# A one-hot MLP on eight cores: index broadcasts of sixteen positions, w1 stored by chunk, and first loads issued by ScalarE

### Which function is being tuned?

```python
def _bn(x, g, b, m, v):
    return g * (x - m) * rsqrt(v + 1e-05) + b
oh = one_hot(z, 48).reshape(4096, 48 * 48)          # z: (4096, 48), int32
x = oh @ w1.T + b1                                  # w1: (512, 2304)
x = relu(_bn(x, g1, be1, m1, v1))
x = relu(_bn(x @ w2.T + b2, g2, be2, m2, v2))       # w2: (256, 512)
for i in range(2):
    r = x
    h = relu(_bn(x @ rw1[i].T + rb1[i], ...))       # rw1[i], rw2[i]: (256, 256)
    h = _bn(h @ rw2[i].T + rb2[i], ...)
    x = relu(h + r)
return (x @ wout.T + bout).reshape(-1)
```

### Which lines change?

The chunks become 16 positions x 8 categories, so six consecutive chunks share a group of positions and there are three index broadcasts, of 256 KB each as before. The array of w1 in HBM is stored chunk by chunk, each chunk being 256 KB in one piece, where before each of the 128 partition rows held all 18 chunks. Chunk 0 is split into pieces of 256 and 256 columns where it was 128 and 384, and its two loads are issued by ScalarE, ahead of its table load, instead of by SyncE.

```diff
-NG, CG = 8, 16
+NG, CG = 16, 8
...
-FIRST_LOADS = [slice(0, P), slice(P, HD1)]
-FIRST_LOAD_OF_BLOCK = [0] + [1] * (M1 - 1)
+FIRST_LOADS = [slice(0, 2 * P), slice(2 * P, HD1)]
+FIRST_LOAD_OF_BLOCK = [0, 0, 1, 1]
...
             def load_w1(i):
                 chunks = slice(W1_FIRST[i], W1_FIRST[i] + W1_LOADS[i])
-                sp.dma_start(w1_raw[:, chunks, :], w1_t[:, chunks, :]).then_inc(w1_in[i], 16)
+                sp.dma_start(w1_raw[:, chunks, :],
+                             w1_t[chunks, :, :].rearrange("c p f -> p c f")
+                             ).then_inc(w1_in[i], 16)
 
             load_z(0)
-            for i, cols in enumerate(FIRST_LOADS):
-                sp.dma_start(w1_raw[:, 0, cols], w1_t[:, 0, cols]).then_inc(w1_first_in[i], 16)
             for i in range(1, len(W1_LOADS)):
                 if W1_FIRST[i] % CGROUPS == 0:
                     load_z(W1_FIRST[i] // CGROUPS)
...
+            for i, cols in enumerate(FIRST_LOADS):
+                act.dma_start(w1_raw[:, 0, cols], w1_t[0, :, cols]).then_inc(w1_first_in[i], 16)
             nc.scalar.activation(table_probe[:, :], nc.const_aps.tensor(0.0, [1, 1], F32), ACT.Sqrt)
...
-        "w1_t": w1.reshape(CHUNKS, P, HD1).transpose(1, 0, 2),
+        "w1_t": w1.reshape(CHUNKS, P, HD1),
```

### What did one profiled run look like?

How to read it: one execution, slowest core, us unless ns; L and a number is a source line. 1 busy time by engine, 2 the same in 40 slices (tenths; PEclk the granted TensorE clock), 3 DMA queues, 4 the chain that set the end, 5 groups by cost and what they waited for, 6 DMA issues and landing times.

```text
span 66.3 us, 722 instructions; the slowest of 8 cores (64.2 to 66.3 us)
## 1 busy us (share of the span) xinstructions
PE 61.5 (93%) x257; PEld 47.7 (72%) x257; DVE 24.9 (38%) x59; ACT 26.4 (40%) x50; POOL 0.3 (1%) x5
## 2 busy tenths in 40 slices
PE   5974779999999999999999999999999999999970
PEld 2312637888888888888888888888888888888510
DVE  2003619856498989997400000000000055005500
ACT  5301434360908181901000264406066645762570
POOL 2000000000000000000000000000000000000000
PEclk9999856999999999999999999999999999999999
DMA  0599799999999999950000000000000000000000
GB/s 0 137 180 149 208 268 306 290 342 250 348 272 345 284 356 409 400 227 0 10 0 0 0 0 0 0 0 0 0 0 0 10 0 0 0 0 0 0 0 1
DMA packets 2745, 7.95 MB, mean 120 GB/s; under 512 B 564, under 2 KB 822, under 8 KB 2614
## 3 DMA queue, kind: packets, MB, share of 16 engines
q1 hardware_dynamic: 2742, 7.90, 40.4%
HBM read 7.90 MB, written 0.00 MB: 119 GB/s over the span
## 4 chain that ended last, share of the span: by engine, by line
PE 82%; DMA 10%; SPq 2%; ACT 2%; issue 1%
PE fc_ps L178 48%; PE fc_ps L226 16%; PE even_ps L226 10%; DMA w_raw<-w_t 10%; PE odd_ps L226 5%; SPq L152 1%; PE odd_ps L257 1%; PE fc_ps L257 1%; SPq L144 1%; ACT w_hi L279 1%; ACT y_row L314 1%
## 5 line engine op out<-in xcount | busy, mean ns | idle before, releaser
L178 PE MATMUL fc_ps<-onehot,w_hi 128*128 128x512 f32 x72 | 22.1, 407 | 2.0 <-ACT w_hi L275 0.8
L178 PE MATMUL fc_ps<-onehot,w_lo 128*128 128x512 f32 x72 | 21.7, 402 | 0.0
L178 PEld LDWEIGHTS fc_ps<-onehot,w_hi 128*128 128x128 f32 x72 | 13.9, 195 | 6.6 <-DVE onehot L326 1.5
L178 PEld LDWEIGHTS fc_ps<-onehot,w_lo 128*128 128x128 f32 x72 | 13.8, 192 | 3.1
L334 DVE TENSOR_TENSOR w_lo<-w_raw,w_hi 128x512 fp32r<-128x512 f32 (+1 forms) x21 | 12.7, 612 | 6.1 <-ACT w_hi L279 4.5
L279 ACT ACTIVATE w_hi<-w_raw 128x512 fp32r<-128x512 f32 x17 | 9.8, 624 | 11.3 <-DMA w_raw<-w_t 11.3
L386 DVE SCALAR_TENSOR_TENSOR presum<-even_ps,bn_scale,x 128x256 f32<-128x256 f32 x4 | 1.8, 485 | 25.3 <-PE even_ps L226 25.3
L326 DVE TENSOR_SCALAR onehot<-z_bc,cats 128x512 fp32r<-128x512 int32 x18 | 8.7, 482 | 3.5 <-DMA z_bc<-z_t 3.5
L265 ACT ACTIVATE h<-fc_ps,bn_shift,bn_scale 128x512 f32<-128x512 f32 x4 | 3.1, 779 | 9.0 <-PE fc_ps L178 9.0
L307 ACT ACTIVATE x<-presum,bn_shift 128x256 f32<-128x256 f32 x8 | 3.8, 508 | 4.0 <-DVE presum L386 4.0
L237 PE MATMUL odd_ps<-const-bfloat16-1.0 128*128 128x512 bf16 x9 | 3.8, 611 | 0.8 <-PEq L428 0.8
(11 more groups left out here) (34 smaller groups left out, 21.1 us busy)
## 6 DMA issues: line engine op xcount, KB each, us to landing
w_raw<-w_t SPq DMA_DIRECT2D x4, 768.0 KB, 13.7
z_bc<-z_t SPq DMA_DIRECT2D x6, 256.0 KB, 10.0
dense_w<-dense_t SPq DMA_DIRECT2D x1, 1536.0 KB, 18.2
w_raw<-w_t SPq DMA_DIRECT2D x3, 256.0 KB, 7.1
w_raw<-w_t SPq DMA_DIRECT2D x1, 512.0 KB, 8.5
w_raw<-w_t SPq DMA_DIRECT2D x1, 192.0 KB, 4.5
w_raw<-w_t SPq DMA_DIRECT2D x1, 64.0 KB, 3.4
vectors<-bn_vectors SPq DMA_DIRECT2D x1, 35.0 KB, 16.1
```

The lines of the kernel that those rows point to most:

```text
L178: return nc.tensor.matmul(fc1_ps[m][:, :], w[:, k, cols], onehot[:, k % SLOTS, :], start=first, stop=last)
```

### How long did it take before?

| What | us |
|---|---|
| device time, median of 3 runs (range) | 68.21 (68.14 to 70.0) |
| span of the profiled execution, slowest core (core 4) | 66.3 |
| spans of the eight cores | 64.2 to 66.3 |
| TensorE busy on core 4 | 61.5 |
| VectorE, ScalarE busy on core 4 | 24.9, 26.4 |
| longest wait of ScalarE: chunks of w1, 8 times | 11.3 |
| wait of VectorE for the first index group | 3.5 |
| chain of core 4: first-layer matmuls, share of span | 48% |

### What did the forecast say?

TensorE was taken as the bound. On the slowest core, 1.0 us from chunk 1's earlier landing plus perhaps half of the low clock's 0.74 us made about 1.4 us: 68.2 to 66.8 us, range 65.5 to 68.2 us.

### Did it help?

Slower: a run takes 2.8% more time than it did.

The changed kernel takes 70.03 us (median of 4 runs, 69.31 to 70.23) against 68.17 us for the kernel before: the ratio is 1.0279 with a 95% interval of [1.0205, 1.0354]. It is slower. The profiled spans go from 64.2 to 66.3 us up to 65.7 to 68.2 us, and the slowest core is now core 0.

What follows compares the result with a forecast made beforehand.

Steps and rivals of the forecast that it cites:

- TensorE bounds the kernel, and it only stands still at the start.: Whole kernel: on the slowest core TensorE waits for chunk 1 of w1 and never stops from 9.72 us on.
- Chunk 1 lands about 1.0 us sooner: Start, slowest core: two issues, 1.04 us together, leave SyncE's queue ahead of chunk 1, moving the end by about 1.0 us.
- the bytes ahead of it stay the same: Loads ahead of chunk 1 at the start: their bytes were taken as unchanged by the change.
- The wider first piece: Chunk 0 at the start: gives TensorE a second block before its first wait; no separate size given.
- The fastest core gains about 0.6 us: Start, fastest core: about 0.6 us gained, as it waits for chunk 0's second piece, whose load shares engines with chunk 1.
- A gain of half of 0.74 us from the clock: Early matmuls, slowest core: perhaps half of the 0.74 us that the low clock costs would be saved.
- A third fewer bytes for later waits: Loads after the start: a third fewer bytes buys nothing, since TensorE isn't waiting for chunk 3.
- The way in which it could end slower: Start: first index load and chunk 0, beside chunk 1, land a microsecond later, clock low longer: 69.2 us; slower outcome chance 0.07.

### Why was the prediction wrong?

The main cause: the first matmul waits for the first index group, and that now lands late. The change makes its outermost dimension 8 copies instead of 16, so 8 DMA engines carry 256 KB that 16 carried, and it puts ScalarE's loads of chunk 0 beside it on those engines. It lands at 6.19 us in the median of the cores instead of 4.50 us, TensorE stands still until then (2.96 us on the slowest core), and runs at half clock for some microseconds afterwards. In the mean of the eight cores the first matmul starts 1.74 us later and the first layer ends 1.67 us later. With only the grouping undone (six groups of 8 positions again) the kernel took 68.11 us, ratio 0.996 [0.985, 1.0069]; with only ScalarE's issues undone 68.86 us, ratio 1.0064 [0.9953, 1.0174]; the changed kernel took 70.03 us, ratio 1.0279. With only the two broadcast dimensions swapped, so that 16 engines carry the load again, it landed at 4.73 us in the median.

The steps of the prediction, one by one:

- "TensorE bounds the kernel, and it only stands still at the start." Right. After the change all 144 first-layer matmuls of the slowest core form one block of 35.87 us behind a single wait.
- Chunk 1 lands about 1.0 us sooner, and brings the end forward by as much. This is the step that failed, in its second half. Chunk 1 did land sooner, at 7.16 us instead of 8.26 us in the mean of the cores, and the waits of TensorE behind its first matmul shrank from 0.92 to 0.01 us. But chunk 1 was no longer what TensorE waited for: the first matmul waited for the first index group and started at 6.95 us instead of 5.21 us. The prediction put that landing into its sum as unchanged. It counted the bytes ahead of a load ("the bytes ahead of it stay the same"), and did not ask how many engines each load runs on. The diff has the answer in one factor, 8 copies in place of 16.
- The wider first piece gives TensorE a second block before its first wait. It landed by 3.0 us on core 0, more than a microsecond sooner than before, and this bought nothing, since the one-hot tile came at 7.69 us.
- The fastest core gains about 0.6 us. It lost instead: the fastest span is 65.7 us, where it was 64.2 us. The second piece of chunk 0, which that core had waited for, was issued 0.9 us sooner (at 1.15 instead of 2.08 us) and landed no sooner, at 6.49 instead of 6.43 us in the median of the cores.
- A gain of half of 0.74 us from the clock. The sign was wrong: TensorE's pause ahead of its first matmul grew from 0.52 to 2.27 us in the mean of the cores, and the slow clock cost 2.18 us instead of 1.34 us. The most that a pair of cores shows is core 0 with chunk 0 issued by SyncE (pause of 1.29 us, full clock) against core 0 of the changed kernel (2.96 us): 1.56 us more for the first eight matmuls and 1.00 us more for the rest.
- A third fewer bytes for later waits buy nothing. That they buy nothing is right in the changed kernel, where TensorE never waited for a later chunk; that they are a third is not, as the kernel moves 7.16 MB instead of 7.95 MB in all, a tenth less. The later loads matter once the start is early: with the two broadcast dimensions swapped, TensorE on core 0 waited 0.33 us for chunk 6, until 18.32 us.
- The way in which it could end slower named the right object, the index load moving beside chunk 0, and the longer low clock, at 69.2 us; it came out at 70.03 us. It was given a chance of 0.07, as if the delay were an accident, while part of it was built into the shape of the load.

The Trainium skill, "DMA: Bandwidth & Descriptors", section "Issuing engines are not separate DMA queues", states that loads issued by different engines run on the same 16 DMA engines and interleave, so that a second issuer only saves issue time. The runs agree that the engines are shared: moving chunk 0 from SyncE to ScalarE, and nothing else, put the landing of the first index group from 4.31 to 4.73 us where 16 engines carry it, and from 5.38 to 6.19 us where 8 do.

What stays open: the slowest core's time with 16 engines restored and all else as in the changed kernel, which rests on a single run (68.23 us; the median core of that run has 65.5 us, as the kernel before); how much the grouping costs without ScalarE's issues, where the changed kernel with chunk 0 issued by SyncE gave a ratio of 1.0064 and the kernel before with the grouping alone one of 1.0266; and whether the storage has a small share, since with it alone undone the median landing stayed at 6.19 us but the ratio was 1.0117.

### What carries over to other kernels?

Before a broadcast load is reshaped, look at the outermost dimension of both of its sides: here 16 copies or 16 positions gave 16 completions and 8 gave 8, and the order of the two broadcast dimensions is free if the data that meets it is stored to match. When a load is moved to a second issuer to come sooner, ask which load then becomes the last one that the first matmul needs, because both share the engines. At the head of a kernel, add to a gap of TensorE what the slow clock behind it costs: here 1.74 us of later start came with 0.84 us more of it in the mean of the cores, and between the slowest core and one that ran at full speed (chunk 0 issued by SyncE) 2.07 us came with 2.56 us. And take away the later waits that the gap swallows, here 0.91 us.

### What did the runs show of the hardware that was not expected?

The storage by chunk makes SyncE's issues stall. Timeline of SyncE's issues in the changed kernel, core 0:

```profile
5.82 0.62 SPq L144 DMA_DIRECT2D z_bc<-z_t  x1
...
6.48 6.08 SPq L148 DMA_DIRECT2D w_raw<-w_t  x2
12.60 2.29 SPq L157 DMA_DIRECT2D vectors<-bn_vectors  x1
```

And with the old storage put back, core 1:

```profile
5.70 0.87 SPq L144 DMA_DIRECT2D z_bc<-z_t  x1
...
6.62 1.44 SPq L148 DMA_DIRECT2D w_raw<-w_t  x2
8.10 0.45 SPq L156 DMA_DIRECT2D vectors<-bn_vectors  x1
```

The same two loads of 768 KB take 6.08 us to issue instead of 1.44 us; over the eight cores it is 2.76 to 6.08 us with the storage by chunk and 1.06 to 1.44 us with the old one. The packets of the core are 3441 instead of 2289, for the same 7.16 MB, since each partition's share of three chunks now lies in three places of 2 KB. Nothing waited for it here, as the loads in flight kept the DMA engines busy.

The mean granted clock of a core can read 1.000 while its matmuls run at half speed: core 0 of the changed kernel shows 1.00 in the stretch in which three matmuls take 1.48 us, where three at full speed take 0.86 us. The durations are the safer reading.
